# X's first half loaded in two quarters, the weights by ScalarE's queue, and ScalarE's drains ahead of its comparisons at the first panel's end

## The edit

In layer 0's node stage the first half of X is loaded as two quarters with a semaphore each, all 12 pieces of X are issued in a row by SyncE, and the five loads of weights and attention vectors are issued by ScalarE. VectorE's statistics and TensorE's transposes wait for a quarter instead of for the half. In both layers, at the end of panel 0 only, ScalarE makes the comparisons for column block 2 of the next panel behind all four drains, where before they lay between the first drain and the second.

```diff
--- before.py
+++ after.py
@@ -702,6 +702,8 @@
             alpha = ALPHAS[layer]
 
             if layer == 0:
+
+                x_first = node_sem(L + "x_first")
                 x_loaded = [node_sem(f"{L}x_loaded{h}") for h in range(2)]
                 loaded = node_sem(L + "loaded")
                 ident_ready = node_sem(L + "ident_ready")
@@ -763,21 +765,14 @@
                 if layer == 0:
                     half = PANELS // 2
 
-                    def load_x(h):
+                    def load_x(a, b, done):
                         for g in range(GROUPS):
                             xv = X[32 * g:32 * g + 32].rearrange("p (c s) f -> p c (s f)", s=SUB)
-                            sp.dma_start(xv[:, half * h:half * h + half], x_g[g][:, half * h:half * h + half])\
-                                .then_inc(x_loaded[h], 16)
-
-                    load_x(0)
-                    sp.dma_start(W_in[:, 0, :], W0).then_inc(loaded, 16)
-                    sp.dma_start(W_in[:, 1, :], W1).then_inc(loaded, 16)
-                    sp.dma_start(W_T[:, 2, :], Wf).then_inc(loaded, 16)
-                    for k, a in enumerate((a0, a1)):
-                        with nc.allow_non_contiguous_dma(reason="256 scalars"):
-                            sp.dma_start(a_cols[:, k, :], a.rearrange("(c p) one -> p (c one)", c=2))\
-                                .then_inc(loaded, 16)
-                    load_x(1)
+                            sp.dma_start(xv[:, a:b], x_g[g][:, a:b]).then_inc(done, 16)
+
+                    load_x(0, half // 2, x_first)
+                    load_x(half // 2, half, x_loaded[0])
+                    load_x(half, PANELS, x_loaded[1])
 
                     sp.wait_ge(prepared, 1)
                     sp.dma_start(prep_w[:, 0:F + 2], W_back[:, 1, :]).then_inc(kept, 16)
@@ -797,6 +792,7 @@
                     nc.gpsimd.affine_select(out=ident[:], in_=ident[:], compare_op=ALU.not_equal, fill=1.0,
                                             base=0, pattern=[[-1, P]], channel_multiplier=1).then_inc(ident_ready, 1)
 
+                    pool.wait_ge(x_first, 16 * GROUPS)
                     for h in range(2):
                         pool.wait_ge(x_loaded[h], 16 * GROUPS)
                         load_adj(pool, 0, h)
@@ -837,8 +833,8 @@
 
                 def to_T(q):
                     k, c = chunks[q]
-                    if layer == 0 and c % (PANELS // 2) == 0:
-                        pe.wait_ge(x_loaded[c // (PANELS // 2)], 16 * GROUPS)
+                    if layer == 0 and c in (0, PANELS // 4, PANELS // 2):
+                        pe.wait_ge((x_first, *x_loaded)[c // (PANELS // 4)], 16 * GROUPS)
                     if k:
 
                         pe.wait_ge(x_added, c + 1)
@@ -916,6 +912,13 @@
             @block.scalar
             def _(act):
                 if layer == 0:
+                    act.dma_start(W_in[:, 0, :], W0).then_inc(loaded, 16)
+                    act.dma_start(W_in[:, 1, :], W1).then_inc(loaded, 16)
+                    act.dma_start(W_T[:, 2, :], Wf).then_inc(loaded, 16)
+                    for k, a in enumerate((a0, a1)):
+                        with nc.allow_non_contiguous_dma(reason="256 scalars"):
+                            act.dma_start(a_cols[:, k, :], a.rearrange("(c p) one -> p (c one)", c=2))\
+                                .then_inc(loaded, 16)
                     act.wait_ge(ident_ready, 2)
                     nc.scalar.activation(spare[:, 0:1], ident[:, 0:1], ACT.Sqrt)
                     act.wait_ge(weights_T, 1)
@@ -994,8 +997,10 @@
                     return last
 
                 if layer == 0:
+                    dve.wait_ge(x_first, 16 * GROUPS)
+                    statistics(range(TILES // 4))
                     dve.wait_ge(x_loaded[0], 16 * GROUPS)
-                    statistics(range(TILES // 2)).then_inc(stats_read, 1)
+                    statistics(range(TILES // 4, TILES // 2)).then_inc(stats_read, 1)
                     dve.wait_ge(loaded, 16 * 5)
                     dve.wait_ge(weights_in, 1)
                     nc.vector.tensor_reduce(W_sum[:, 0, :], W_T, AX.X, ALU.add).then_inc(summed_w, 1)
@@ -1479,13 +1484,17 @@
                     norm_parts(act, w - 1)
                 if more:
                     gate_last(act, w + 1, 1, False)
+
+                first = isinstance(w, int) and w == 0
                 drain_sums(act, w, (0,))
-                if more:
+                if more and not first:
                     gate_last(act, w + 1, 2, False)
                 drain_sums(act, w, (1,))
                 if layer == 1 and not more:
                     experts.turned(act, 0)
                 drain_sums(act, w, (2, 3))
+                if more and first:
+                    gate_last(act, w + 1, 2, False)
                 if layer == 1 and more and w >= 1:
                     if w >= 2:
                         ranks_out(act, w - 2, PS[:, 3, 0:(SUB + 1) * E])
```

## What the kernel has to compute

```python
def _L0_gnn_ref(node, adj, W, a):
    h = node @ W
    s1 = h @ a[:Fdim, 0]
    s2 = h @ a[Fdim:, 0]
    e = jax.nn.leaky_relu(s1[:, None] + s2[None, :], negative_slope=0.01)
    e = jnp.where(adj > 0, e, jnp.float32(NEG_INF))
    att = jax.nn.softmax(e, axis=1)
    return h + att @ node
...
x = x + _L0_gnn_ref(_layernorm(x, axis=-1), adj, L0_gnn_W, L0_gnn_a)
x = x + _L0_ffn_ref(_layernorm(x, axis=-1)[None], L0_ffn_weight, L0_ffn_bias)[0]
x = x + _L1_gnn_ref(_layernorm(x, axis=-1), adj, L1_gnn_W, L1_gnn_a)   # slope 0.2, returns att @ Wh
x = x + _L1_ffn_ref(_layernorm(x, axis=-1)[None], ...)[0]              # 8 experts, top 2
```

## Baseline

| | |
|---|---|
| time, median of 3 runs | 686.07 us (685.83 to 686.29) |
| profiled execution | 685.47 us, span 683.8 us |
| busy: TensorE, VectorE, ScalarE, GpSimd | 616.5, 563.8, 463.7, 291.7 us |
| chain that ended last | TensorE 72%, VectorE 13%, ScalarE 5% |
| granted TensorE clock, mean | 0.976 |

### Its profile

The page is one execution under the profiler, slowest core; times in us unless marked ns, Lnnn a source line. Parts: engine busy times, 40 slices in busy tenths (PEclk is TensorE's granted clock), DMA queues, the critical chain, the costliest instruction groups (busy, mean ns, idle before and its releaser), DMA issues.

```text
span 683.8 us, 17173 instructions
## 1 busy us (share of the span) xinstructions
PE 616.5 (90%) x5932; PEld 527.8 (77%) x5932; DVE 563.8 (82%) x1443; ACT 463.7 (68%) x738; POOL 291.7 (43%) x411
## 2 busy tenths in 40 slices
PE   3658799999999999896999999999999989999980
PEld 2636688888888888785788888888888877878860
DVE  5899988998988988789978878797989887756493
ACT  2989878777787875369877574756667457655541
POOL 3721344343444410220042146456474527777771
PEclk9979999999999999998999999999999999999996
DMA  9976778989889820000050041003000225451445
GB/s 165 103 78 61 78 65 80 100 78 92 76 80 96 70 28 0 0 3 17 1 80 16 1 133 40 21 28 94 34 29 5 64 69 144 115 139 59 153 141 168
DMA packets 48948, 47.90 MB, mean 70 GB/s; under 512 B 7493, under 2 KB 42133, under 8 KB 48885
## 3 DMA queue, kind: packets, MB, share of 16 engines
q0 software_dynamic: 22464, 25.08, 32.5%
q1 hardware_dynamic: 25078, 20.18, 11.8%
q10 hardware_dynamic: 1344, 1.84, 1.0%
HBM read 84.74 MB, written 12.66 MB: 142 GB/s over the span
## 4 chain that ended last, share of the span: by engine, by line
PE 72%; DVE 13%; ACT 5%; issue 4%; POOL 3%; DMA 2%; SPq 0%; DVEq 0%; ACTq 0%; POOLq 0%
PE PS L1420 55%; PE PS L1853 4%; PE PS L1827 4%; POOL ys L1769 3%; DVE V L1231 3%; DVE work L1224 2%; PE PS L875 2%; ACT work L273 2%; DVE work L1259 1%; DVE X L987 1%; DVE work L265 1%; PE PS L854 1%; PE PS L1821 1%; PE PS L1796 1%; DMA X<-in_x 1%
## 5 line engine op out<-in xcount | busy, mean ns | idle before, releaser
L1420 PE MATMUL PS<-V,work 128*128 128x258 f16 x3536 | 394.0, 273 | 4.4 <-ACT work L1466 2.9
L1420 PEld LDWEIGHTS PS<-V,work 128*128 128x128 fp8e4 x3536 | 341.9, 97 | 54.6 <-issue 8.9
L273 ACT ACTIVATE work<-s_row,s_big 128x512 uint8<-128x512 f32 (+1 forms) x270 | 213.2, 861 | 75.0 <-DVE work L1259 65.4
L265 DVE TENSOR_SCALAR work<-s_row,neg_s 128x512 uint8<-128x512 f32 (+1 forms) x242 | 138.3, 572 | 0.0
L1259 DVE TENSOR_TENSOR work<-mask,work 128x512 uint32<-128x512 uint32 x128 | 88.5, 692 | 52.5 <-PE PS L1420 37.6
L229 POOL DMA_DIRECT2D raw<-in_adj x128 | 70.9, 558 | 107.3 <-DVE turned L238 87.5
L1282 DVE TENSOR_TENSOR work<-mask,work 128x512 uint32<-128x512 uint32 x126 | 92.1, 731 | 0.1
L1392 PE MATMUL PS<-V,work 128*128 128x258 f16 x512 | 64.3, 285 | 15.4 <-DVE work L1259 13.0
L1623 POOL TENSOR_TENSOR work<-work 128x258 f32<-128x258 f32 x56 | 44.8, 809 | 71.1 <-ACT work L1466 67.7
L603 POOL DMA_INDIRECT xs<-mask x56 | 62.5, 1116 | 29.1 <-issue 14.9
L1392 PEld LDWEIGHTS PS<-V,work 128*128 128x128 fp8e4 x512 | 50.7, 102 | 28.9 <-DVE V L1231 14.2
(11 more groups left out here) (230 smaller groups left out, 599.5 us busy)
## 6 DMA issues: line engine op xcount, KB each, us to landing
raw<-in_adj POOLq DMA_DIRECT2D x128, 128.0 KB, 6.4
mask<-xs SPq DMA_DIRECT2D x70, 64.5 KB, 2.0
s_row<-s_rows SPq DMA_DIRECT2D x14, 256.0 KB, 4.0
V<-ys SPq DMA_DIRECT2D x7, 512.0 KB, 4.9
X<-in_x SPq DMA_DIRECT2D x8, 256.0 KB, 5.2
mask<-in_L_ffn_W SPq DMA_DIRECT2D x2, 1024.0 KB
out_x<-X ACTq DMA_DIRECT2D x28, 64.0 KB
xs<-raw SPq DMA_DIRECT2D x2, 516.0 KB
```

What stands on the lines that cost most here:

```text
L265: last = nc.vector.tensor_scalar(gate8[j % 2][:, :, s], s1_row[:, w % 2, :], neg_s2[:, SUB * j + s:SUB * j + s + 1], float(ONE_BYTE), ALU. ...
L273: last = nc.scalar.activation(gate8[j % 2][:, :, s], s1_row[:, w % 2, :], ACT.Relu, scale=BIG, bias=s2_big[:, SUB * j + s:SUB * j + s + 1])
L1420: last = nc.tensor.matmul(acc(ib, m), lhs[:, s, ib * P:ib * P + P], V[m][:, SUB * j + s, :], start=(j == 0 and s == 0), stop=(j == PANELS ...
```

## Timing with the edit

About level: a run takes 0.37% less time than it did.

The changed kernel takes 684.10 us (median of 8 runs, 683.49 to 684.75); the kernel before, run beside it, 686.65 us (8 runs, 685.83 to 687.58). The ratio is 0.9963, 95% interval 0.9954 to 0.9972, so about 2.5 us less (1.9 to 3.2). The profiled execution took 684.0 us, span 682.3 us.

What follows compares the result with a forecast made beforehand. The prediction took TensorE's waits for ScalarE's drains at the first panel change, and X's arrival at the start, as the limits. Gains of 1.05 + 0.55 + 0.3 = 1.9 us took 686.07 to 684.2 us, range 682.9 to 685.5 us.

Steps and rivals of the forecast that it cites:

- 1.05 us in layer 0: End of layer 0's first row panel: second block free before TensorE wants it, third and fourth just in time; about 1.05 us go.
- 0.55 us in layer 1: Same place in layer 1: GpSimd's additions hold up the drains, the fourth block was already waited for; 0.55 us counted.
- 0.3 us at the start: Start: VectorE does half of X's first half about 1.3 us sooner, but next needs X's second half; 0.3 us, an estimate.
- The wait that was to go: Start of panel 1: TensorE stands 1.08 us (layer 0) and 0.96 us (layer 1) until ScalarE has drained the second block.
- the moved comparisons end about when VectorE wants them: Behind the four drains: the moved comparison ends about when VectorE wants it, two column blocks later, so it costs nothing.
- TensorE would run without gaps behind the drains: Behind the first panel change of both layers: TensorE runs without gaps, so both layers' gains reach the end.
- X's second half sets the pace: Start: VectorE next needs X's second half, whose bytes go out only some half a microsecond sooner, on busy transfer engines.
- The other side named in the prediction: Weights delay X's halves and first adjacency loads about 1 us; late comparisons hold up VectorE's masks; about 687.0 us; slower 0.05.

## Review

### Why the prediction came true in its total, and where its terms were off

The measured gain comes from ScalarE draining all four blocks of sums before it makes the two comparisons, at the first panel change of both layers: TensorE no longer stands about 1 us for the second block. With these reordered drains alone the kernel had a ratio of 0.9976 (0.9966 to 0.9986) to the kernel before, about 1.6 us less; with the new start alone it had 1.0010 (1.0001 to 1.0019). The whole change had 0.9963 (0.9954 to 0.9972) in one set of runs and 0.9981 (0.9972 to 0.9989) in another. The forecast was 684.2 us, a gain of 1.9 us made up of 1.05 us in layer 0, 0.55 us in layer 1 and 0.3 us at the start; 684.10 us was measured. That the two agree to 0.1 us is in part luck: the forecast counted from 686.07 us, and the kernel before, run beside the changed one, took 686.65 us, so the gain was 2.5 us (1.9 to 3.2) in that set and 1.3 us (0.8 to 1.9) in the other. The forecast gain lies at the edge of both. The main mechanism holds; all three terms need correction.

**The wait that was to go, went.** The prediction said that TensorE stands for the second drain, 1.08 and 0.96 us, because ScalarE makes two comparisons between the first drain and the second. Right: with the drains in one go these two waits are gone in every trace, TensorE's busy time is the same (616.6 against 616.5 us), and its waits for drains fell from 2.9 to 1.0 us over the kernel. That the moved comparisons end about when VectorE wants them, and cost nothing, is right in its result alone: in layer 1 VectorE stood 0.35 us for one in the first trace of the changed kernel (at 350.34 us) and 1.13 us in the second (at 351.17 us), but in neither did that reach TensorE.

**Layer 0 gave 0.75 us, not 1.05.** The failed step is that TensorE would run without gaps behind the drains. Panel 1 went from 29.69 to 28.94 us, and took 28.93 to 29.03 us in four more traces with the reordered drains. At the second drain itself 1.24 us went (from the panel's first product to its ninth, 2.12 us before and 0.88 us after), but 0.69 us of it turned into a new wait: TensorE was through column block 0 earlier than VectorE was through the masks of column block 1, and stood 0.59 us. VectorE was late since the earlier drains also bring GpSimd's additions earlier, onto VectorE's comparison and AND: these took 0.92 and 1.10 us instead of 0.51 and 0.69 us, and the second mask was done at 86.81 us, 0.82 us later than before. With two additions held back, the AND took 0.69 us, the gap vanished, and column block 0 took 3.52 us instead of 4.28 us. The Trainium skill, page "SBUF — State Buffer", section "SBUF: two separate sides", says that VectorE and GpSimd share one pair of ports, held exclusively for a whole instruction, and that a VectorE operation with two inputs in SBUF contends with a GpSimd operation that reads SBUF. The trace agrees that the AND is slower beside an addition, 1.10 against 0.69 us; that one engine waits for the whole of the other's instruction, no run here shows. On the same page, under "Who interferes with whom", the Trainium skill names tensor_scalar, the operation of the comparison, among those that can enter a mode in which they contend with GpSimd, when their operands meet some conditions; the trace agrees that it contends, 0.92 against 0.51 us. The 0.75 us is made up of 0.55 us ahead of column block 1 and 0.20 us behind it: in the kernel before, GpSimd issued the adjacency loads at 89.61 us and VectorE's transpose at 98.08 us stood 0.88 us for the bytes, and TensorE lost 0.19 us behind it at 101.69 us; in the changed kernel they go out at 88.19 us and nobody stands for them. That second part was not in the forecast.

**Layer 1 gives either 0.5 or 1.1 us; 0.55 was the price of one case.** The term was worked out from a trace in which GpSimd's constants ended after the first drain, so that GpSimd's additions came late and the fourth drain stood 0.38 us for them. When they end late, panel 1 takes 30.94 us before and 30.43 or 30.44 us with the reordered drains, a gain of 0.5 us. When they end early it takes 30.75 us with the old order and 29.62 to 29.64 us with the new, a gain of 1.1 us. The trace before happened to be of the late kind and the trace after of the early kind, 1.30 us apart. In the late kind the same memset took 0.62 instead of 0.20 us, ScalarE's third drain stood 1.15 us for GpSimd, and TensorE 0.65 us for that drain, so that TensorE would run without gaps fails here too. With the constants moved behind the additions panel 1 took 29.62 us. Why GpSimd's constants take longer in one execution than in another is open.

**The start gave nothing; 0.3 us was forecast.** The reason forecast was that X's second half sets the pace; it is only one of two, and what the prediction left out is the adjacency. VectorE's first transpose stood 0.35 us for the adjacency bytes in the kernel before already. An operation that already waits for bytes gains nothing when the work ahead of it is done earlier. With the start alone VectorE was 0.72 us ahead at its factors and then stood 1.33 us for those bytes. In all eight traces that transpose starts at 17.7 to 18.3 us, with the old start and with the new. Nor is it the moment of issue: with the first adjacency load issued at 6.56 instead of 9.17 us it still began at 17.74 us. The bytes land behind X's last piece in either case. The transfer engines are busy from 2 to 18 us in both kernels (share 1.09, 181 and 183 GB/s), which agrees with other queues and pieces changing only the order in which the same bytes come; that this is the cause is argued and not shown.

**The other side named in the prediction.** It was that the weights delay X and the adjacency load, and that the comparisons hold up the masks. X's first half did come later by 0.7 us and the first adjacency load was issued 1.1 us later, but the transpose lost nothing. The masks were held up in layer 0, but by GpSimd's additions and not by the comparisons, and by less than the drains gained. It did not lead to a slower kernel, though the interval of the start alone allows up to 1.3 us; what that would be is open.

**What stays open.** Executions of one kernel differ by about as much as each term. Two sources show in the traces. The first attention product came at 45.38 to 46.06 us, with no order between old and new starts; where the granted clock was 1.00 from 20 to 26 us it came at 45.38 to 45.61 us, where it was 0.72 at 45.86 to 46.06 us, and in one trace with 0.74 at 45.52 us. And from layer 1's last attention product to the end it takes 124.89 to 125.68 us, in kernels that are the same there (124.89 us in the trace before, 125.33 us in the trace after). So the two ratios of the whole change, 0.9963 and 0.9981, are not reconciled beyond that; the traces bear out 1.25 to 1.85 us for the panel changes together, which lies within the interval of the second and just under that of the first.

### What to carry to other kernels

When an engine off the critical path is served earlier, ask which others it starts earlier: here the drains released GpSimd's additions onto VectorE's masks, and in layer 0 0.69 of 1.24 us turned into a new wait. Ahead of a term for work moved forward, read what the next operations wait for: one that already stands for bytes takes the whole lead. And read a term of half a microsecond from more than one execution, since a neighbour that ends 1 us earlier or later can double it, as it did here.

### What the runs showed of the hardware

VectorE's comparison (one 128x512 input) and AND (two inputs) were stretched from 0.51 and 0.69 us to about 0.9 and 1.1 us where GpSimd additions of two 128x258 inputs ran beside them, and were back at the short times as soon as the addition was moved away (AND 0.69, second comparison 0.52 us). GpSimd's small operations were not alike in two executions of the same kernel: one memset took 0.20 or 0.62 us at the same place, and the row of constants 3.76 or 4.67 us. TensorE's granted clock was at its lower level (1.2 GHz) in different stretches between 21 and 52 us from one trace to another: before, it was 0.79 on average from 26 to 34 us and 0.74 from 34 to 45.3 us; after, 1.00 and 0.52.
